# A two-layer transformer kernel on eight cores: standardised x ahead of the new cell, early loads in another order and layout, value products with V as the weights

**Profile.** The page is one execution under the profiler, slowest core; times in us unless marked ns, Lnnn a source line. Parts: engine busy times, 40 slices in busy tenths (PEclk is TensorE's granted clock), DMA queues, the critical chain, the costliest instruction groups (busy, mean ns, idle before and its releaser), DMA issues.

```text
span 355.2 us, 5743 instructions; the slowest of 8 cores (340.4 to 355.2 us)
## 1 busy us (share of the span) xinstructions
PE 317.1 (89%) x2196; PEld 266.4 (75%) x2196; DVE 168.3 (47%) x389; ACT 120.8 (34%) x330; POOL 75.0 (21%) x90
## 2 busy tenths in 40 slices
PE   6249899899899799989979999997999888999995
PEld 2147778799698598968959977796977365899993
DVE  3323597555765725576543452363132342434454
ACT  3124444543454335444523445442122140300110
POOL 5273150600340700160250021007030200000000
PEclk9757999999999979999967999996589985999999
DMA  7899701100010100000000000000019999000000
GB/s 144 214 253 292 255 2 45 44 0 2 0 44 2 45 0 2 0 2 2 0 2 0 3 0 2 1 2 0 0 54 331 328 346 347 16 0 3 1 2 12
DMA packets 9727, 24.81 MB, mean 70 GB/s; under 512 B 902, under 2 KB 7210, under 8 KB 8548
## 3 DMA queue, kind: packets, MB, share of 16 engines
q1 hardware_dynamic: 9444, 24.21, 21.8%
q0 software_dynamic: 256, 0.24, 1.1%
HBM read 24.34 MB, written 0.10 MB: 69 GB/s over the span
## 4 chain that ended last, share of the span: by engine, by line
PE 78%; DVE 9%; DMA 4%; ACT 3%; issue 3%; SPq 1%; POOL 1%; DVEq 0%; POOLq 0%; ACTq 0%
PE bank L501 12%; PE bank L741 9%; PE bank L533 7%; PE bank L535 7%; PE bank L519 6%; PE bank L476 6%; PE bank L478 5%; PE bank L477 5%; DMA w_raw<-in_w 4%; PE bank L751 4%; PE bank L489 4%; PE bank L525 2%; PE bank L609 2%; PE bank L711 2%; PE bank L561 2%
## 5 line engine op out<-in xcount | busy, mean ns | idle before, releaser
L345 POOL TENSOR_TENSOR RS<-MV,nhalf 100x1 f32<-100x1 f32 x18 | 10.3, 570 | 196.0 <-DVE MV L924 187.2
L788 ACT ACTIVATE P<-bank,nmax 100x361 f32<-100x361 f32 x64 | 35.5, 560 | 46.9 <-DVE nmax L953 46.9
L501 PEld LDWEIGHTS bank<-v,PTs 128*100 128x100 f32 (+1 forms) x384 | 40.2, 182 | 10.3 <-issue 8.8
L501 PE MATMUL bank<-v,PTs 128*100 128x64 f32 (+1 forms) x384 | 45.1, 272 | 1.2 <-DVE PTs L959 0.7
L953 DVE TENSOR_REDUCE nmax<-bank 100x1 f32<-100x361 f32 x64 | 31.0, 526 | 11.1 <-PE bank L519 11.1
L741 PEld LDWEIGHTS bank<-yT,w_raw 128*128 128x128 f32 x288 | 33.3, 192 | 0.5
L533 PE MATMUL bank<-xT,WF 128*128 128x100 f32 x192 | 33.0, 300 | 0.5 <-ACT xT L772 0.5
L741 PE MATMUL bank<-yT,w_raw 128*128 128x100 f32 x288 | 33.3, 275 | 0.0
L959 DVE COPY PTs<-bank 128x300 f32<-128x300 f32 x32 | 14.9, 467 | 37.4 <-PE bank L489 37.2
L535 PE MATMUL bank<-cell,WF 128*128 128x100 f32 x192 | 32.6, 297 | 0.0
L931 DVE TENSOR_TENSOR kT0L<-bank,kT0H 128x362 fp32r<-128x362 f32 x32 | 17.1, 535 | 29.4 <-ACT kT0H L772 29.3
(11 more groups left out here) (215 smaller groups left out, 622.4 us busy)
## 6 DMA issues: line engine op xcount, KB each, us to landing
w_raw<-in_wmoe SPq DMA_DIRECT2D x9, 1536.0 KB, 22.0
cT<-in_ctx_t SPq DMA_DIRECT2D x8, 362.0 KB, 4.3
WF<-in_wffn SPq DMA_DIRECT2D x1, 2048.0 KB, 21.6
w_raw<-in_w SPq DMA_DIRECT2D x3, 512.0 KB, 13.0
Wlat<-in_wlat SPq DMA_DIRECT2D x1, 768.0 KB, 7.9
X<-in_x SPq DMA_DIRECT2D x1, 600.0 KB
w_raw<-in_wo SPq DMA_DIRECT2D x1, 512.0 KB, 16.3
Wctx<-in_wctx SPq DMA_DIRECT2D x1, 512.0 KB, 7.8
```

The costliest lines, as they stand in the source:

```text
L501: m = pe.matmul(bank[7][0:S, h * DH:(h + 1) * DH], PTs[0:k, g % 2, i * S:(i + 1) * S], v0[0:k, b % 2, i, h * DH:(h + 1) * DH], start=i == ...
L788: act.activation(P[:, g % 3, 0:L], SBANK[g % AHEAD][0:S, 0:L], ACT.Exp, bias=nmax[:, g:g + 1], accum_out=esum[:, g:g + 1]).then_inc(expd, 1)
```

**Old kernel.**

| what | value |
|---|---|
| median of 3 runs | 357.19 us (356.57 to 357.73) |
| the profiled execution | 357.09 us, span 355.2 us |
| busy, share of the span | TensorE 89%, weight loads 75%, VectorE 47%, ScalarE 34%, GpSimd 21% |
| granted TensorE clock, tenths, 40 slices | `9757999999999979999967999996589985999999` |
| TensorE's waits for the standardised x (L525 on L927), up to 262 us | 11.7 us in 6, longest 2.5 us |
| TensorE busy, 15 to 22 us and 60 to 100 us | 1.16 us of 7.00, 37.30 us of 40.00 |

**Reference program.**

```python
# layer 0, attention: x (8, 100, 256), context (8, 361, 192)
x = x + tanh(g_xattn[0]) * (softmax(q @ k.T * scale) @ v @ Wo + bo)   # q of layernorm(x), k and v of context
# layer 0, recurrence over the blocks, xt = layernorm(x)[b]
ft = sigmoid(xt @ wf.T + c @ uf.T + bf)
it = sigmoid(xt @ wi.T + c @ ui.T + bi)
gt = tanh(xt @ wc.T + c @ uc.T + bc)
c = ft * c + it * gt
x = x + tanh(g_ffn[0]) * tanh(x_norm @ wo.T + c_final @ uo.T + bo)
# layer 1: masked cross attention (latents layernorm(x)), then router, top 4 of 32 experts and 4 shared ones
```

**Modification.** Five things. The loads of the start come in another order, K's and Q's weights in two column halves, each split into high and low parts by itself; the host lays the inputs out by partition, so that every partition's data is contiguous, and small constants come as one tile on SyncE's queue. The value products have V as the weights and the turned probabilities as the moving operand: each head of a pair fills one half of the array's columns and writes one half of the output's partitions, so the result is already transposed. The reciprocals of the sums, spread over the head's columns, are transposed in its place, and the normalising is done on the transposed result. x is standardised (`x1_norm`) ahead of `new_cell` and of the statistics of later blocks. Filler products at the start are 6 and one after each of two jobs, in place of 4.

```diff
@@ loads (SyncE)
-            load_ct(0)
-            sp.dma_start(chunks(raw[:, 0, :], KD), as_rows(w0[0, :, :])).then_inc(ld_wk, 16)
-            sp.dma_start(X[:, 0:2, :], x[0:2].rearrange("b s d -> s b d")).then_inc(ld_x, 16)
-            sp.dma_start(ident[:, :], ident_in).then_inc(ld_x, 16)
-            sp.dma_start(chunks(raw[:, 1, :], KD), as_rows(w0[1, :, :])).then_inc(ld_wv, 16)
-            sp.dma_start(chunks(rawq, KD), as_rows(w0[2, :, :])).then_inc(ld_wq, 16)
-            load_ct(1)
+            sp.dma_start(X[:, 0:2, :], chunks(x[:, 0:2 * D], 2)).then_inc(ld_x, 16)
+            sp.dma_start(ident[:, :], ident_in).then_inc(ld_x, 16)
             load_ct(0)
+            load_half(raw_k, 0, 0, ld_wk)
+            load_half(raw_q, 2, 0, ld_wq)
+            for i in range(2):
+                sp.dma_start(raw_v[:, i * HALF:(i + 1) * HALF], w0[1, i]).then_inc(ld_wv, 16)
+            load_half(raw_k, 0, 1, ld_wk)
+            load_half(raw_q, 2, 1, ld_wq)
             load_ct(1)
+            sp.dma_start(consts[:, :], consts_in).then_inc(ld_small, 16)
...
@@ order of the jobs
-        BEFORE0 = [("k", 0, 0), ("xt", 0), ("q", 0, 0)]
+        BEFORE0 = [("xt", 0), ("k", 0, 0), ("q", 0, 0)]
-            table = {(0, 0): [("v", b, 2), ("ot", b - 1)], ...
+            table = {(0, 0): [("v", b, 2)], ...
-                     (3, 0): [("k", n, 1)], (3, 1): [("v", n, 1), ("gi", b - 1)]}
+                     (3, 0): [("k", n, 1)], (3, 1): [("v", n, 1), ("ot", b), ("gi", b - 1)]}
@@ value products (TensorE)
-            def values0(g):
+            def values0(p):
...
                 for i, k in enumerate((128, 128, LR)):
-                    m = pe.matmul(bank[7][0:S, h * DH:(h + 1) * DH], PTs[0:k, g % 2, i * S:(i + 1) * S],
-                                  v0[0:k, b % 2, i, h * DH:(h + 1) * DH], start=i == 0, stop=i == LT - 1)
-                m.then_inc(pvd, 1)
+                    for e in range(2):
+                        h = 2 * c + e
+                        m = pe.matmul(bank[7][e * DH:(e + 1) * DH, c * S:(c + 1) * S], v0[0:k, b % 2, i, h * DH:(h + 1) * DH],
+                                      PTs[0:k, e, i * S:(i + 1) * S], start=i == 0, stop=i == LT - 1)
+                        if i == LT - 1:
+                            m.then_inc(pvd, 1)
@@ normalising (VectorE)
-            def normalise(b):
+            def sums_inverted(b):
                 g0 = b * H0
                 dve.wait_ge(expd, g0 + H0)
-                own_result(dve.reciprocal(esum[:, g0:g0 + H0], esum[:, g0:g0 + H0]))
-                dve.wait_ge(pvd, g0 + H0)
-                dve.tensor_tensor(osb[:, b % 2, :].rearrange(...), bank[7][0:S, :].rearrange(...), esum[...].broadcast_to([S, H0, DH]), ALU.mult).then_inc(normed, 1)
+                dve.reciprocal(inverse[:, :].rearrange("p (h d) -> p h d", d=DH),
+                               esum[:, g0:g0 + H0].unsqueeze(2).broadcast_to([S, H0, DH])).then_inc(recd, 1)
...
+            def normalise(b):
+                dve.wait_ge(e1a, J1.emptied(("ot", b))[1])
+                dve.wait_ge(pvd, (b + 1) * H0)
+                dve.tensor_tensor(oT0[:, :], bank[7][:, 0:4 * S], inverse_t[:, :], ALU.mult).then_inc(normed, 1)
@@ order on VectorE
+                if c == 1 and b:
+                    x1_norm(b - 1)
                 if c == 1 and b >= 2:
                     new_cell(b - 2)
                 if c < 2 and ahead:
                     n = b + 2 + c
                     dve.wait_ge(ld_xrest, 16)
                     stats(X[:, n, :], 0, n, st0)
-                if c == 1 and b:
-                    x1_norm(b - 1)
```

More of the change, by code:

```diff
@@ L76, in before, with build @@
         return self.left[same[-1]] if same else None
-def build(nc, x, own, ctx, ctx_t, mask, rows, cols, w0, wo0, wffn, wlat, wctx, wo1, wrt, wmoe, ident_in, out):
+def build(nc, x, consts_in, ctx, ctx_t, mask, rows, w0, wo0, wffn, wlat, wctx, wo1, wrt, wmoe, ident_in, out):
     F = mybir.dt.float32
@@ L96, in build @@
         ROWS = 4 + NE
-        rowb = sb("rowb", [128, ROWS])
+        consts = sb("consts", [128, ROWS + NCOLS + NB])
+        rowb, colv, ownb = consts[:, 0:ROWS], consts[:, ROWS:ROWS + NCOLS], consts[:, ROWS + NCOLS:ROWS + NCOLS + NB]
         gains = sb("gains", [128, 4])
-        ownb = sb("ownb", [128, NB])
-        colv = sb("colv", [128, NCOLS])
         half_bias = sb("half_bias", [128, 4])
@@ L124, in build @@
         esum = sb("esum", [S, HEADS0 + H1])
-        osb = sb("osb", [S, 2, I0])
+        spare = sb("spare", [128, 2, I0])
+        osb = spare[0:S, :, :]
+        inverse, inverse_t = spare[0:S, 0, :], spare[:, 1, 0:4 * S]
         oTh = sb("oTh", [128, 2, 4, S], R)
@@ L156, in build, with half_of @@
         w_raw = [sb(f"w_raw{i}", [128, 3 * PART]) for i in range(EARLY_GROUPS)]
-        raw = w_raw[0][:, 0:2 * KD * I0].rearrange("p (g n) -> p g n", g=2)
-        rawq = w_raw[0][:, 2 * KD * I0:3 * KD * I0]
+        HALF = KD * I0 // 2
+        raw_k, raw_v, raw_q = (w_raw[0][:, i * KD * I0:(i + 1) * KD * I0] for i in range(3))
+        def half_of(slot, i):
+            return chunks(slot[:, i * HALF:(i + 1) * HALF], KD)
         def in_slot1(lo, n, k):
@@ L179, in build @@
         kT0 = [sb(n, [128, 2, 4, LE], R, early) for n in ("kT0H", "kT0L")]
+        oT0 = sb("oT0", [128, 4 * S], F, early)
         v0 = sb("v0", [128, 2, LT, I0], F, early)
@@ L214, in part @@
             return w_raw[g][:, p * PART:(p + 1) * PART]
[L216 removed]
+        names = ["ld_x", "ld_xrest", "ld_small", "ld_wv", "ld_wo", "ld_ctok", "ld_l1", "ld_wf", "ld_mask", "stored",
                  "init",
@@ L219, in build @@
                  "plink",
-                 "tanh_g", "whi", "zeroed", "biased", "wsplit0", "wv_split", "wo_split", "ct_split",
+                 "tanh_g", "whi", "zeroed", "biased", "k_split", "q_split", "wv_split", "wo_split", "ct_split",
                  "st0", "rs0", "xn0", "st1", "rs1", "xn1",
                  "j1", "e1a", "e1v", "h1",
-                 "scored", "maxed", "expd", "ptd", "pt_a", "pt_v", "pvd", "normed",
+                 "scored", "maxed", "expd", "ptd", "pt_a", "pt_v", "pvd", "recd", "normed", "oth", "otl",
                  "celld", "own_x", "own_t",
@@ L231, in build @@
         sems = {n: sem(n) for n in names}
[L232 to L234 removed]
+        (ld_x, ld_xrest, ld_small, ld_wv, ld_wo, ld_ctok, ld_l1, ld_wf, ld_mask, stored, init, link, plink,
+         tanh_g, whi, zeroed, biased, k_split, q_split, wv_split, wo_split, ct_split, st0, rs0, xn0, st1, rs1, xn1, j1, e1a, e1v, h1,
+         scored, maxed, expd, ptd, pt_a, pt_v, pvd, recd, normed, oth, otl, celld, own_x, own_t, cst, crs, cnd, kss, knd, mask_set,
          hx_done, thd, st2, rs2, z2d, ztd, zt_a, zt_v, qkd, vd, sqd, qss, rqd, qknd, qktd, qt_v, kt_a, v_a,
@@ L238, in build @@
         ld_ct = [sem("ld_ct0"), sem("ld_ct1")]
+        ld_wk = [sem("ld_wk0"), sem("ld_wk1")]
+        ld_wq = [sem("ld_wq0"), sem("ld_wq1")]
         ld_we = [sem(f"ld_we{g}") for g in range(NGROUPS)]
@@ L254, in around0 @@
             return keys
-        BEFORE0 = [("k", 0, 0), ("xt", 0), ("q", 0, 0)]
+        BEFORE0 = [("xt", 0), ("k", 0, 0), ("q", 0, 0)]
         FIRST0 = [("k", 0, 1), ("v", 0, 0), ("v", 0, 1)]
-        AFTER0 = [("ot", NB - 1), ("gc", NB - 2), ("wo", NB - 1)] + [("kt", i) for i in range(LT)] + [(n, NB - 1) for n in ("x1", "gf", "gi", "gc")]
+        AFTER0 = [("gc", NB - 2), ("wo", NB - 1)] + [("kt", i) for i in range(LT)] + [(n, NB - 1) for n in ("x1", "gf", "gi", "gc")]
         def left_by(key):
@@ L264, in left_by @@
                 return "dve"
-            return "act" if key[0] in ("x1", "gf", "gi", "gc", "kv", "kt") else "both"
+            return "act" if key[0] in ("ot", "x1", "gf", "gi", "gc", "kv", "kt") else "both"
         J1 = Jobs([bank[i] for i in (4, 5, 0, 1, 6)], [bank[1], bank[6], bank[0]],
@@ L286, in load_ct, with load_half @@
                     sp.wait_ge(ct_split, b - 1)
-                sp.dma_start(cT[:, s, :, :], ctx_t[:, b, :].rearrange("(k p) n -> p k n", p=128)).then_inc(ld_ct[s], 16)
-            def as_rows(w):
-                return w.rearrange("(k p) n -> p k n", p=128)
+                sp.dma_start(cT[:, s, :, :], chunks(ctx_t[b], KD)).then_inc(ld_ct[s], 16)
+            def load_half(slot, g, i, done):
+                sp.dma_start(slot[:, i * HALF:(i + 1) * HALF], w0[g, i]).then_inc(done[i], 16)
             def load_group(g):
@@ new lines, in _ @@
+            load_half(raw_k, 0, 1, ld_wk)
+            load_half(raw_q, 2, 1, ld_wq)
+            load_ct(1)
+            sp.dma_start(consts[:, :], consts_in).then_inc(ld_small, 16)
+            sp.dma_start(bob[:, 0, :], rows[0:D].partition_broadcast(S)).then_inc(ld_small, 16)
+            sp.dma_start(bob[:, 1, :], rows[2 * D:3 * D].partition_broadcast(S)).then_inc(ld_small, 16)
+            sp.dma_start(bo_row[:, :], rows[D:2 * D].partition_broadcast(1)).then_inc(ld_small, 16)
```

(149 more changed lines are left out.)

15 lines of the change are left out of this document (1 added, 14 removed).

**Effect.** Change in run time: +2.4%.

The changed kernel took 366.4 us (median of 4 runs), the kernel before 357.06 us beside it: a ratio of 1.0235, interval 1.0187 to 1.0283. The profiled execution took 366.08 us with a span of 364.3 us.

The account below looks back on a forecast made before the run. The prediction took TensorE to bound the stage from the first query product to layer 0's end. Start 9, value products 9, order 6 and clock 5, less 2 given back, made 27 us less: 330 us, range 316 to 344.

Parts of the forecast that it names:

- the sum of the gains: Whole kernel: 9 us from the start, 9 from value products, 6 from order, 5 from the clock, before 2 off.
- the softmax chain: VectorE's and ScalarE's softmax work, taken as unchanged; TensorE meets it sooner, so 2 us of the gains are given back.
- the 27 us: Whole kernel: the forecast net gain, 9 + 9 + 6 + 5 - 2, giving 330 us.
- the order: TensorE's 11.7 us of waits for standardised x: taking cell operations out of the chain saves 6 us.
- the value products: Column halves overlap in part: a pair takes 0.8 us in place of 1.08, so 32 pairs save 9 us.
- the start: First query product, behind early loads: about 1.1 MB needed in place of 2.1, and shorter splits, 9 us less.
- The strongest way to slower: Value products: column halves don't overlap, a pair takes 1.7 us, about 362 us in all; slower at all given 0.05.
- The clock's part: Behind TensorE's waits for standardised x: fewer gaps where the clock falls give perhaps 5 us more.

**Why the prediction was wrong.**

**The main cause.** The change made the kernel slower because VectorE now takes eight reciprocals of 100x512, 3.34 us each, and TensorE's list has the transposes of their result right behind one V product. TensorE stood 21.2 us in eight waits there, and the granted clock fell behind them. With the reciprocal taken of the 100x8 sums and spread by a copy, the kernel took 332.6 us, 33.8 us less than the changed kernel's 366.4 (32.5 less than the 365.1 us behind its ratio). It takes both, the width and the place: with the wide reciprocal kept and its transposes put later, behind the next block's third V product, it took 334.4 us.

**The step that failed.** The prediction set the sum of the gains at 29 us, took 2 us off and said that the softmax chain of VectorE and ScalarE was unchanged. It had no term for the reciprocal, and so put at nothing, without a reason, an operation that the change spreads over the heads' columns. Where the kernel before took a reciprocal of 100x8 (0.20 us) and one multiplication of 100x512 (0.69 us), the changed one divides 100x512 numbers. With the measured 33.8 us for it the sum comes out at 357.2 - 27 + 33.8 = 364 us, near the 366.4 us measured. That the 27 us fit is luck: without the wide reciprocal the kernel gained 25 us, but the order was worth far more than its term, the value products nothing and the start less than half, as told below. The 2 us taken off for meeting the softmax chain sooner were too few as well: TensorE's waits for the turned probabilities rose from 0.7 to 11.7 us. The strongest way to slower that it named, column halves that don't overlap, did not happen.

The price could have been asked for. A copy of the same 100x512 shape takes 0.43 us in the kernel with the small reciprocal, and the reciprocal 3.34 us, 7.8 times as much. The Trainium skill's page "VectorE: DVE Perf Modes", in "First, the fixed hardware budget", says that a reciprocal runs as an iterated division with a repeat count of 8. The 7.8 copies are in keeping with that; the rows show the price and not the count.

**The clock.** The waits account for 19.3 us of the loss (21.2 less the 1.9 that were left with the small reciprocal). The rest is the clock: over the 4.8 us behind each of the eight gaps it was 0.50 six times, 0.65 and 0.66. The same 2204 instructions kept TensorE busy 311.4 us in the changed kernel and 295.7 with the small reciprocal on the profiled cores, 306.2 and 298.0 on core 0. Waits and clock together give 35.0 and 27.5 us, where the spans differ by 34.4 and 27.0. With filler products in the gaps the granted clock from 45 to 270 us was 0.97 in place of 0.89, and a sum over that run gives the clock about 16 us.

**The start: right in place, mostly given back.** It was put at 9 us; the first query product came 8.2 us sooner. At the end, the earlier loads with split halves, with the changed fillers, are worth about 4 us: the kernel before with the order alone took 336.2 us, the changed one with the old value products, so with order and loads, 332.0 us, and their intervals overlap. In the changed kernel the lead is 9.7 us at the first value products (24.68 us for 34.37) and 5.6 us at the second (34.13 for 39.70). Part of that goes here, in the profiled core's timeline of VectorE and then of GpSimd:

```profile
30.03 2.42 DVE L1096 TENSOR_SCALAR bob<-bob,gains 100x256 f32<-100x256 f32 x1
```

```profile
29.88 2.43 POOL L428 TENSOR_TENSOR Wo0L<-w_raw,Wo0H 128x1024 fp32r<-128x1024 f32 x1
```

The scaling of a bias (TENSOR_SCALAR) takes 2.42 us beside GpSimd's splitting of Wo, 0.35 us in the kernel before, where the two did not meet; TensorE's longest wait for turned probabilities, 4.4 us on this core, follows. On core 0 of the same execution GpSimd's splitting ended at 30.2 us, ahead of the scaling, which took 0.34 us there, and the longest such wait was 1.7 us. The page "SBUF — State Buffer" of the Trainium skill says, in "SBUF: two separate sides", that GpSimd shares a pair of ports with those operations of VectorE that use two ports, and that the one which starts first keeps the pair for its whole instruction while the other blocks. The rows agree in that the scaling started 0.15 us behind the splitting and ended 0.14 us behind its end; that it uses two ports no row shows.

**The order: right in kind, far too small.** Standardising x ahead of the new cell was put at 6 us of waits and 5 us of clock. With that alone, the kernel before took 336.2 us, 21.5 us less: 9.7 us of waits, and a clock that went from 0.92 to 1.00 in layer 0 behind the start. The clock's part was the term set too low: the same 2196 instructions kept TensorE busy 317.1 us before and 303.9 us here, 13.2 us less, of which 2.6 us came back as new waits for turned probabilities. The prediction saw the clock fall in one row, a pair of value products that took 2.19 us; that one stands behind a wait of 2.39 us, not the longest, and two waits of 2.54 us were followed by the half clock as well.

**The value products: right in size, worth nothing.** A pair takes 0.67 us to the next start where 0.8 was forecast. But with loads and order changed and no wide reciprocal, the kernel takes 332.6 us with the new products and their way of normalising, and 332.0 us with the old. Of 17.1 us less work, 7.5 us return as idle time ahead of those products, where TensorE got ahead of VectorE's copies (12.0 us of waits for them in place of 5.9). All other work of TensorE takes 7.6 us longer on the slowest cores (270.5 us for 262.9), with the granted clock at 0.96 for 0.99 over layer 0. Four cores kept 0.99 with the new products and gained nothing either, so the clock is not the whole account; what else takes the gain was not shown.

**What to carry to other kernels.**

When a change moves an operation from a small tile to a spread one, price the operation by a row of its own kind, not as an elementwise operation of that size; a reciprocal cost 7.8 copies here. Then ask where the waiting engine's list comes to the result: the eight of 3.34 us on VectorE cost nearly nothing where the transposes stood behind a third V product as well (334.4 us for 332.6 with the small reciprocal), and 33.8 us in all when the transposes came next. A gap on TensorE can cost more than it lasts: here 19.3 us of waits cost 8 to 16 us more in clock. And work taken out of a loop that another engine feeds may bring nothing, as the value products show.

**What the runs showed of the hardware that was not expected.**

- Two value products on the two halves of the array's columns overlap, to judge by the time: 12 instructions with 100 columns in 0.67 us, where 12 with 64 columns on the whole width took 1.08 us. Their weight loads fell from 1.13 to 0.54 us at the same time, and which of the two gave more is open.
- VectorE's reciprocal of 100x512 float32 took 3.34 us, every time to within 4 ns; a copy of that shape 0.43 us.
- That same copy took 1.55 us once, and the scaling of 100x256 numbers 2.42 us for 0.35, each beside a GpSimd operation of 1.7 to 2.4 us.
- In the kernel before, the granted clock was 0.50 to 0.54 over the 4.8 us behind TensorE's three waits for x of 2.39 to 2.54 us, and 1.00 behind the four of 0.26 to 1.55 us. With the seven waits cut to two, of 1.2 us at most, 0.92 became 1.00 in layer 0 behind the start.
